# Attention output transposed by DMA, and the last two decoded down tiles read where VectorE leaves them

**Trace summary.** One profiled execution on the slowest core, in us unless ns is written; L12 is line 12 of the kernel. 1 busy time (PEld: TensorE's weight loads), 2 busy tenths in 40 slices (PEclk: granted clock), 3 DMA queues, 4 the chain that ended last, 5 costly groups with the idle time before them and its releaser, 6 DMA issues.

```text
span 2129.5 us, 31045 instructions; the slowest of 8 cores (2121.6 to 2129.5 us)
## 1 busy us (share of the span) xinstructions
PE 2070.1 (97%) x10177; PEld 960.2 (45%) x10177; DVE 1827.7 (86%) x2171; ACT 1931.2 (91%) x1168; POOL 167.4 (8%) x293
## 2 busy tenths in 40 slices
PE   5899999999999999999999999999999999999997
PEld 2444444444444444444444444444444444444443
DVE  3677889898888888898998888989998989999895
ACT  4799999999999999999999899999999999889794
POOL 1200000000000000001000000000001112112110
PEclk9999999999999999999999999999999999999999
DMA  9992144443443244439433444444435578878673
GB/s 202 217 190 74 60 119 119 116 95 126 129 119 115 94 119 119 121 109 191 114 129 134 144 141 137 149 139 139 149 129 167 161 207 218 221 211 231 179 195 119
DMA packets 134465, 311.42 MB, mean 146 GB/s; under 512 B 59810, under 2 KB 59938, under 8 KB 130082
## 3 DMA queue, kind: packets, MB, share of 16 engines
q1 hardware_dynamic: 94418, 173.10, 26.4%
q0 software_dynamic: 39888, 136.33, 25.8%
HBM read 254.87 MB, written 76.02 MB: 155 GB/s over the span
## 4 chain that ended last, share of the span: by engine, by line
PE 76%; DVEq 10%; DVE 5%; ACT 3%; issue 3%; DMA 2%; ACTq 0%; SPq 0%; POOL 0%; POOLq 0%
PE kvb L999 23%; PE pp L522 14%; PE kvb L1024 7%; PE pp L507 6%; PE ps_o L507 6%; DVEq L406 5%; PE pp L999 5%; PE pp L980 3%; PE pp L1024 3%; ACT pln L368 3%; PE kvb L1016 2%; DVE wdec L407 2%; DVEq L531 2%; PE ps_o L980 2%; PE ps_o L1024 1%
## 5 line engine op out<-in xcount | busy, mean ns | idle before, releaser
L368 ACT ACTIVATE pln<-gi,bi,sc 128x2048 uint16<-128x2048 bf16 x870 | 1765.7, 2087 | 119.8 <-DVE wdec L407 118.7
L407 DVE TENSOR_TENSOR wdec<-wdec,pln 128x2048 uint16<-128x2048 uint16 x903 | 1106.2, 1225 | 127.5 <-ACT pln L368 47.9
L999 PE MATMUL kvb<-xown,wring 128*128 128x512 bf16 x2304 | 508.3, 379 | 0.0
L522 PE MATMUL pp<-wv_bf,xmid 128*128 128x512 bf16 x1536 | 348.8, 380 | 16.0 <-ACT vbuf L541 15.8
L999 PEld LDWEIGHTS kvb<-xown,wring 128*128 128x128 bf16 x2304 | 223.4, 98 | 259.2
L522 PEld LDWEIGHTS pp<-wv_bf,xmid 128*128 128x128 bf16 x1536 | 149.2, 98 | 203.2 <-issue 28.2
L1024 PE MATMUL kvb<-w3r,hT 128*128 128x512 bf16 x860 | 210.8, 380 | 7.8 <-DMA w3r<-wh 7.8
L339 POOL DMA_DIRECT2D gi<-gidx x110 | 62.3, 567 | 1571.5 <-ACT pln L368 923.4
L507 PE MATMUL pp<-wk_bf,xmid 128*128 128x512 bf16 x768 | 173.5, 379 | 0.0
L507 PE MATMUL ps_o<-wk_bf,xmid 128*128 128x512 bf16 x768 | 173.5, 379 | 0.0
L1024 PEld LDWEIGHTS kvb<-w3r,hT 128*128 128x128 bf16 x860 | 84.2, 98 | 109.8 <-issue 8.8
(11 more groups left out here) (115 smaller groups left out, 1497.7 us busy)
## 6 DMA issues: line engine op xcount, KB each, us to landing
gi<-gidx POOLq DMA_DIRECT2D x110, 512.0 KB, 4.1
wring<-wh SPq DMA_DIRECT2D x86, 512.0 KB, 3.6
wh<-wdec POOLq DMA_DIRECT2D x69, 512.0 KB, 3.5
xt<-xb SPq DMA_DIRECT2D x32, 1024.0 KB, 7.3
wh<-wdec SPq DMA_DIRECT2D x60, 512.0 KB, 3.4
w3r<-wh SPq DMA_DIRECT2D x43, 512.0 KB, 7.2
gi<-gidx SPq DMA_DIRECT2D x19, 512.0 KB, 9.3
wk_bf<-wk POOLq DMA_DIRECT2D x16, 512.0 KB, 30.9
```

The lines of the kernel that those rows point to most:

```text
L368: scalar.activation(out[:], gi[k % 2][:].bitcast(BF16), AF.Abs, bias=bi8[:, p : p + 1], scale=sc8[:, p : p + 1]).then_inc(s_pl, 1)
L407: vector.tensor_tensor(wdec[k % 2][:], wdec[k % 2][:], pln[(7 * k + m) % NS][:], ALU.min).then_inc(s_mn, 1)
L522: i = tensor.matmul(pp[1][:], xT(t, dc), wv_bf[:, j, dc, :], start=(dc == 0), stop=(dc == DC - 1))
L999: i = tensor.matmul(bank[g % 6][:], wring[k % 3][:, dc * 128 : (dc + 1) * 128], xown[:, dc, h2 * 512 : (h2 + 1) * 512], start=(dc == 0), s ...
```

**Starting point.**

- time, median of 3: 2133.89 us
- the profiled execution's own time, and its span on the slowest core: 2131.11 us, 2129.5 us
- mean granted TensorE clock, eight cores: 0.993 to 0.997
- busy in the span: PE, ScalarE (ACT), VectorE (DVE): 97%, 91%, 86%
- chain of work that ended last, by engine: PE, DVEq, DVE, ACT, DMA: 76%, 10%, 5%, 3%, 2%
- gate stage, 1350 to 1407 us (four steps): busy PE, ACT, DVE: 57.0, 54.2, 52.4 us of 57
- down stage, 2010 to 2104 us: busy PE, ACT, DVE: 92.4, 84.7, 83.8 us of 94
- PE waiting in the down stage, all of it: one wait, for the read of a down tile: 7.8 us, ends at 2110.2 us
- granted clock from 2104 to 2126 us: 0.77
- wring<-wh, 86 loads in the gate stage: issue to landing: 3.6 us median
- xmid<-xn, 24 DMA transposes in the K/V stage (128x2048 bf16 each): issue to landing: 4.1 us median, 7.5 at most

**Computes.**

```python
xn = layernorm(x)
# attention: Q, K get relu and a decay over positions
KV   = einsum('bhnd,bhne->bhde', K, V)
Z    = 1 / (einsum('bhnd,bhd->bhn', Q, K.sum(2)) + 1e-6)
attn = (einsum('bhnd,bhde->bhne', Q, KV) * Z) -> [b, n, 2048]  @ Wo.T + bo
# feed-forward, weights looked up: gate, up [5504, 2048], down [2048, 5504]
ffn  = (silu(xn @ lut[gate_idx].T) * (xn @ lut[up_idx].T)) @ lut[down_idx].T
y    = x + attn + ffn
```

**Modification.** Two parts. In the first, the 16 PE transposes and two VectorE copies per block of 128 tokens give way to one DMA transpose on the sync queue, `aO` to `OTs`, placed behind the load of every eighth `wring` tile from the thirteenth on. In the second, the last two of the 129 decoded tiles are neither written to `wh` nor read back: the matmuls take them from `wdec`, and wait for VectorE's last minimum of the tile.

```diff
-        def oT_pe(tensor, t, hf):
-            tensor.wait_ge(s_oe, 6 * t + 5 + hf)
-            for c in range(8):
-                h = hf * 8 + c
-                i = tensor.transpose(rbank[hf][:, c, :], aO[:, h * 128 : (h + 1) * 128], eye_sb[:])
-            i.then_inc(s_ot, 1)
-
-        def oT_evict(vector, t, hf):
-            vector.wait_ge(s_ot, 2 * t + hf + 1)
-            vector.tensor_copy(OTs[:, hf * 8 : (hf + 1) * 8, t * 128 : (t + 1) * 128],
-                               rbank[hf]).then_inc(s_oT, 1)
+        def oT_dma(sync, t):
+            sync.wait_ge(s_oe, 6 * (t + 1))
+            sync.dma_start_transpose(OTs[:, :, t * 128 : (t + 1) * 128], aO[:]).then_inc(s_oT, 16)
...
                     sync.dma_start(out=wring[k % 3][:], in_=wh[k, :, :]).then_inc(s_wr[k % 3], 16)
+                    if k >= 12 and k % 8 == 4 and (k - 12) // 8 < OT:
+                        oT_dma(sync, (k - 12) // 8)
...
-                    last = IC if q == 3 else NW3 + (q * IC + IC - 8 - 4) // 4
+                    last = IC - 2 if q == 3 else NW3 + (q * IC + IC - 8 - 4) // 4
...
-                    dec_out(gpsimd, k)
+                    if k < NK - 2:
+                        dec_out(gpsimd, k)
...
+                        k = NG + n3
+                        direct = k >= NK - 2
                         if n3 > w3_seen[0]:
                             w3_seen[0] = n3
-                            tensor.wait_ge(s_w3[n3 % NW3], 16 * (n3 // NW3 + 1))
+                            if direct:
+                                tensor.wait_ge(s_mn, 7 * (k + 1))
+                            else:
+                                tensor.wait_ge(s_w3[n3 % NW3], 16 * (n3 // NW3 + 1))
+                        w3 = wdec[k % 2][:].bitcast(BF16) if direct else w3r[n3 % NW3][:]
```

More of the change, by code:

```diff
@@ L254, in build @@
         ps_u = kvb[4][:].bitcast(BF16).rearrange("p (a b) -> p a b", a=8)
-        rbank = [b[:].bitcast(BF16).rearrange("p (a b) -> p a b", a=8) for b in (pp[1], ps_o)]
         dbank = [kvb[4], pp[0], pp[1], ps_o, kvb[0], kvb[1], kvb[2], kvb[3]]
@@ L300, in build @@
         s_oe = sem("s_oe")
-        s_ot = sem("s_ot")
         s_oT = sem("s_oT")
@@ L576, in o_mm @@
             h0, n = GRP[g]
-            if g > 1:
+            if 6 * t + g >= 2:
                 tensor.wait_ge(s_oe, 6 * t + g - 1)
-            elif t > 0:
-                tensor.wait_ge(s_oT, 2 * t - 1 + g)
             for i in range(n):
@@ L597, in o_norm @@
             if g == 0 and t > 0:
-                vector.wait_ge(s_ot, 2 * t)
+                vector.wait_ge(s_oT, 16 * t)
             vector.tensor_tensor(aO[:, h0 * 128 : (h0 + n) * 128].rearrange("p (a b) -> p a b", a=n),
@@ L749, in _ @@
                         dec_idx(gpsimd, k + 2)
-                    dec_out(gpsimd, k)
+                    if k < NK - 2:
+                        dec_out(gpsimd, k)
                     c = k - tile_at(PL_G[36])
                     if 0 <= c < 4:
-                        gpsimd.wait_ge(s_oT, 2 * OT)
+                        gpsimd.wait_ge(s_oT, 16 * OT)
                         gpsimd.dma_start(out=wos[c // 2][:, c % 2 * 4 : c % 2 * 4 + 4, :],
@@ L931, in _ @@
                                              bank[(4 * ic + 2 + h2) % 6][:], ALU.mult).then_inc(s_h, 1)
[L932 to L936, removed]
+                        if 0 <= t < OT and s < 3:
+                            o_norm(vector, t, 2 * s + h2)
                 for q in range(4):
@@ L1003, in _ @@
                             t, s = divmod(ic - 2, 4)
[L1004 to L1008, removed]
+                            if m == 1 and 0 <= t < OT and s < 3:
+                                o_mm(tensor, t, 2 * s + h2)
                 w3_seen = [-1]
@@ L1020, in mm @@
                         n3, r = divmod(q * IC + ic, 4)
+                        k = NG + n3
+                        direct = k >= NK - 2
                         if n3 > w3_seen[0]:
                             w3_seen[0] = n3
-                            tensor.wait_ge(s_w3[n3 % NW3], 16 * (n3 // NW3 + 1))
+                            if direct:
[3 more added lines that the diff above has]
+                        w3 = wdec[k % 2][:].bitcast(BF16) if direct else w3r[n3 % NW3][:]
                         return tensor.matmul(dbank[t][:], hT[:, ic, t * 128 : (t + 1) * 128],
-                                             w3r[n3 % NW3][:, r * 512 : (r + 1) * 512],
+                                             w3[:, r * 512 : (r + 1) * 512],
                                              start=False, stop=(ic == IC - 1), skip_group_check=True)
@@ L1030, in _ @@
                             if t == 0:
-                                tensor.wait_ge(s_oT, 2 * OT)
+                                tensor.wait_ge(s_oT, 16 * OT)
                             if t in (0, 1, 6, 7):
```

**Outcome.** The edit saved 0.69% of the run time.

The changed kernel takes 2118.78 us against 2133.89 us before (medians of five executions each). Executions in which the cores of one die ran at a lower granted clock are left out of every comparison from here on, which leaves medians of 2118.7 us (four executions) and 2133.5 us (three). That is 14.8 us less; the ratio is 0.9931, with a 95% interval of 0.9911 to 0.995, or 10.7 to 19.0 us. The profiled execution after spans 2117.1 us on its slowest core, 2112.3 to 2117.1 us over the eight.

What follows compares the result with a forecast made beforehand. The prediction took gapless PE to bound the gate stage and PE's wait for the last tile the end: 7.2 + 6.7 + 2 = 15.9 us off 2133.9, about 2118 us, 8 times in 10 between 2111 and 2130.

Steps and rivals of the forecast that it cites:

- PE runs without a gap in the gate stage, so what leaves its queue shortens the stage: Gate stage: 16 groups of eight PE transposes, 0.45 us each in the chain, leave PE's queue; 7.2 us saved.
- The copies taken off VectorE bring nothing of their own, and VectorE keeps up with the shorter stage: Gate stage: VectorE loses 16 copies of 0.68 us, 10.9 us, more than PE loses; nothing counted beyond the 7.2 us.
- The decoding moves forward with the stage: Decoding, tied to the steps, moves forward with the shortened gate stage; no separate size.
- The last tile is there 6.7 us earlier, PE waits 1 us instead of 7.8: Kernel end: reading the decoding buffer avoids a 2.90 us write and 3.24 us read; about 6.7 us gained.
- About 2 us of slow clock come back: Kernel end, behind PE's wait: 16 matmuls took 5.44 us against the usual 3.45; about 2 us if PE hardly stops.
- The DMA transposes hide: Gate stage: slowest transpose, 7.5 us, plus ring load, 3.6 us, fit between about 1347.4 and 1361 us; no cost.
- The strongest way to the other side: Gate stage: transposes delay ring loads, PE waits about 4 us in each of eight blocks, 32 us; about 2150 us.

**Why the prediction was right.**

The prediction was 2118 us, 8 times in 10 between 2111 and 2130; the measured time is 2118.78. The mechanism was right as well as the number. **The main cause of the gain is that two pieces of work left PE's path: the 128 transposes on PE (7.1 us of the gate stage), and the write and read of the last tile through DRAM (6.7 us of PE's waiting, and 2.5 us of matmuls at the low clock behind it).** Each was seen alone. With the DMA transposes alone, the gate stage (the gate and up matmuls, with the attention output slipped in between) fell from 608.5 to 601.4 us, and the end stayed as it was within 0.6 us. With the direct read alone, the gate stage stayed at 608.6 us, PE's wait fell from 8.0 to 1.1 us, and the last stretch from 19.0 to 16.6 us.

- **PE runs without a gap in the gate stage, so what leaves its queue shortens the stage: 7.2 us forecast.** Right: 7.1 us. When the PE transposes were put back beside the DMA transposes, with nobody reading them and the copies still gone, the stage was 608.5 us again. The price per transpose is read from the chain, not from the length of an instruction: eight took 0.45 us, 0.056 us each, although a single one of them is recorded with 219 ns: their records overlap.
  The Trainium skill, "TensorE: Matmul & The Clock Gate", Part 4: PE-mode transpose, gives about 275 ns for a transpose of 128x128 within a kernel; taken as PE's cost, that would be an estimate of 128 x 0.275 = 35 us for this change. The trace disagrees with such a use of it: 7.1 us were saved.

- **The copies taken off VectorE bring nothing of their own, and VectorE keeps up with the shorter stage.** Right in the sum, with a reason that was not needed. The forecast said that VectorE keeps up because it loses more work than PE. With the 16 copies of 0.68 us left in, the gate stage still took 601.4 us, PE's last wait was 1.4 us, and the kernel took 2116.13 us: VectorE would have kept up without losing anything. Its busy time of 52.4 in 57 us, with its queue waits, looked nearly full, but it still stood waiting for PE's results now and then: 11.0 us between 1180 and 1600 us before the change, 4.6 us with the copies kept in the shorter stage.

- **The decoding moves forward with the stage.** Right. In the down stage decoding is nearly saturated (ScalarE 84.7 and VectorE 83.8 of 94 us busy), and it might have held the end where it was. With the DMA transposes alone, the time from the start of the down stage to the last tile was 403.1 us against 403.0 before: the last tile came earlier by all that the gate stage had lost, as it should where the steps of the matmuls pace the decoding.

- **The last tile is there 6.7 us earlier, PE waits 1 us instead of 7.8.** Right: on the means of eight cores, PE's wait went from 8.04 to 1.32 us, and the stretch from the start of the down stage to the last tile from 402.96 to 396.24 us, both 6.72 us. What is left of the wait is VectorE's last minimum.

- **About 2 us of slow clock come back.** Right, a little small: the last stretch fell from 19.0 to 16.5 us, 2.5 us. The forecast counted only the 16 matmuls of 5.44 us; the four ahead of them had been slow too (1.86 us on the slowest core, where after the change they take 1.02). With the DMA transposes alone, which kept the 8 us wait, the granted clock stood at 0.50 for the matmuls right behind it and back at 1.00 before the last tile was done. With the wait at 1.3 us it stayed at 1.00 until the matmuls were done. That the idle time, and nothing else in the trip through DRAM, brought the clock down is not shown apart, because the two went together.
  The Trainium skill, "TensorE: Matmul & The Clock Gate", Part 1: The HAM clock gate, calls the slow state the default, out of which activity lifts the engine; the traces agree, in that the low clock was seen behind the 8 us without matmuls and not behind the short wait.

- **The DMA transposes hide.** Right, with one size off: the forecast took 7.5 us for the slowest landing, and the slowest of the eight on the slowest core took 9.9 us (median 4.6). The sync queue stood 37.7 us in eight waits for the normalised output, and still PE waited for no ring load. The forecast reckoned one block through and added the whole landing of the transpose to that of the next ring load. In that block the transpose was issued at 1347.69 us and held the queue for 1.75 us only, not until it landed 5.7 us after its start. The next ring load went out at 1349.60 us and landed at 1356.8 us, 7.2 us later and not 3.6, while PE, by the queue's own waits for it, took that tile up at about 1362.7 us. Put beside the PE transposes, too, the DMA transposes left the gate stage at its old 608.5 us. The strongest way to the other side, PE waiting 4 us for late ring loads in each of eight blocks, did not happen once.

The sum by stages is 7.15 + 6.72 + 2.54 = 16.4 us, against 15.9 forecast and 14.8 us between the medians. The spans of the two profiled executions differ less, 12.7 us on the mean of the cores, because the gate stage started 3.7 us later in the one of after (1100.25 against 1096.58 us). Over six profiled executions, with the same code up to there, that start lay between 1095.8 and 1100.2 us on the mean. So the terms were forecast well, but that the whole time came within 1 us of the forecast is in part luck.

The traces show what goes with the moving start. Ahead of the gate stage, the granted clock stood at its low level, 1.2 GHz, for 17.5 us in all in the changed kernel's execution, 12.4 us in the one of before, and 11.5 us in the one that began earliest, with the PE transposes kept (means of eight cores). With half of that time counted as lost, the start lies later by about 1.05 us for each us lost, over the 48 cores of the six executions (correlation 0.88). Which of the two brings the other about, and why it differs from execution to execution, was not tried.

**What to carry to other kernels.**

When one engine runs without gaps through a stage, the work to move off it is found in the chain of work, at the price the chain gives; an engine that looks nearly full beside it may still have room, so leave its relief out of the sum, or keep the work on it and see. Where the last thing a kernel does is to consume a tile that was just made on the chip, read it where it was made: the trip through DRAM cost the write, the read and then the low clock behind the wait. Compare stages, core by core, rather than whole spans: the gate and down stages here repeat within about 1 us, while the start of the gate stage moves by several.

**What the runs showed of the hardware beyond that.**

On the slowest core after, a DMA transpose of 128x2048 two-byte elements held the sync queue for 1.75 to 3.75 us while it was issued (2.55 us median), where issuing a plain 512 KB load took 0.32 us (median). The profile counts 76,386 packets under 512 B after the change and 59,810 before, about 2,070 more for each of the eight transposes. The ring loads beside them landed a little later, 3.7 us against 3.4 us median between 1180 and 1600 us. All of it had room here; whether a shorter ring would leave it room was not tried.
